# Linear attention by 32-row products with a transposed state; SiLU attention's head outputs packed into one bank

**Profiler page.** One profiled execution on the slowest core, in us unless ns is written; L12 is line 12 of the kernel. 1 busy time (PEld: TensorE's weight loads), 2 busy tenths in 40 slices (PEclk: granted clock), 3 DMA queues, 4 the chain that ended last, 5 costly groups with the idle time before them and its releaser, 6 DMA issues.

```text
span 186.0 us, 2814 instructions; the slowest of 8 cores (185.0 to 186.0 us)
## 1 busy us (share of the span) xinstructions
PE 165.4 (89%) x936; PEld 97.2 (52%) x936; DVE 122.9 (66%) x274; ACT 108.3 (58%) x282; POOL 70.0 (38%) x73
## 2 busy tenths in 40 slices
PE   7986864999898979998998899899899998799992
PEld 2564631334554655542554654465347994356940
DVE  5778999997999999996414463257950024457255
ACT  3169996864888659988669655028544431057200
POOL 1220277868977865793280100012620000117010
PEclk9999699688999999999999999999999999999999
DMA  4999960000010000120003000000000000000000
GB/s 64 292 300 328 329 247 2 2 0 12 15 17 14 13 5 0 28 73 14 0 5 89 24 0 4 0 0 4 0 2 0 0 4 0 4 0 0 0 2 14
DMA packets 6894, 8.85 MB, mean 48 GB/s; under 512 B 2912, under 2 KB 5728, under 8 KB 6624
## 3 DMA queue, kind: packets, MB, share of 16 engines
q1 hardware_dynamic: 6880, 8.68, 15.8%
HBM read 7.24 MB, written 0.07 MB: 39 GB/s over the span
## 4 chain that ended last, share of the span: by engine, by line
PE 47%; DVE 18%; ACT 11%; issue 11%; POOL 7%; DMA 3%; SPq 1%; POOLq 0%; DVEq 0%
PE ps L1415 45%; DVE hst L753 6%; ACT ps L1169 4%; POOL hc L502 3%; DMA w_inner<-pack_inner 3%; ACT hst L1302 1%; DVE relu_u L886 1%; DVE dbu L738 1%; PE ps L1423 1%; POOL att L356 1%; DVE hc L967 1%; DVE xn L616 1%; ACT cbc L1182 1%; DVE stat L601 1%; ACT L1113 1%
## 5 line engine op out<-in xcount | busy, mean ns | idle before, releaser
L502 POOL TENSOR_TENSOR hc<-hst,cbc 128x1024 f32<-128x1024 f32 x14 | 33.0, 2360 | 15.1 <-DVE hst L753 14.4
L1415 PE MATMUL ps<-hc,w_first 128*128 128x512 f32 x64 | 33.2, 643 | 2.1 <-POOL hc L502 2.0
L409 POOL TENSOR_TENSOR rstd<-veps,mhalf 128x2 f32<-128x2 f32 x10 | 7.0, 701 | 72.6 <-DVE veps L611 72.6
L1169 ACT ACTIVATE ps<-delta,acol 128x256 f32<-128x256 f32 x64 | 27.0, 474 | 5.0 <-DVE hst L753 4.7
L738 DVE TENSOR_TENSOR dbu<-du,ps 128x1024 f32<-128x1024 f32 x16 | 19.4, 1219 | 2.1 <-PE ps L1415 1.2
L1415 PE MATMUL ps<-parts 128*128 128x512 bf16 x70 | 19.5, 421 | 1.2 <-DVE parts L624 1.2
L753 DVE TENSOR_TENSOR_SCAN hst<-ps,hst,dbu 128x512 f32<-128x512 f32 x16 | 19.6, 1269 | 0.2
L753 DVE TENSOR_TENSOR_SCAN hst<-ps,dbu 128x512 f32<-128x512 f32 x16 | 19.0, 1211 | 0.0
L1415 PEld LDWEIGHTS ps<-hc,w_first 128*128 128x128 f32 x64 | 11.5, 198 | 13.6 <-issue 8.0
L1415 PE MATMUL ps<-parts,pickb 128*128 128x256 bf16 x64 | 11.5, 286 | 4.7 <-ACT cbc L1182 4.5
L1415 PEld LDWEIGHTS ps<-parts 128*128 128x128 bf16 x70 | 7.2, 107 | 9.9 <-issue 4.3
(11 more groups left out here) (230 smaller groups left out, 330.7 us busy)
## 6 DMA issues: line engine op xcount, KB each, us to landing
w_soft<-pack_soft SPq DMA_DIRECT2D x1, 2060.0 KB, 17.3
w_xatt<-pack_xatt SPq DMA_DIRECT2D x1, 1041.0 KB, 11.5
q_slots<-qparts SPq DMA_DIRECT2D x16, 64.0 KB, 2.6
w_linatt<-pack_linatt SPq DMA_DIRECT2D x1, 897.0 KB, 20.3
w_moe<-pack_moe SPq DMA_DIRECT2D x1, 588.0 KB, 18.8
w_moe<-pack_moe SPq DMA_DIRECT2D x1, 580.0 KB, 21.1
w_mixer<-pack_mixer SPq DMA_DIRECT2D x1, 552.0 KB, 6.7
w_inner<-pack_inner SPq DMA_DIRECT2D x1, 512.0 KB, 5.6
```

The lines of the kernel that those rows point to most:

```text
L409: nc.gpsimd.tensor_tensor(rstd[:, b, :], veps[:, b, :], mhalf[:, :], ALU.pow).then_inc(s["rstd_ready"], 1)
L502: nc.gpsimd.tensor_tensor(hc[:, p % 2], hst[:, 2 * i:2 * i + 2], cbc[:, p % 2].rearrange("p k (o t) -> p k o t", o=1) .to_broadcast([P, 2, ...
L1169: ins = a.activation(ps[:, DA_BANK[k], dh * S + dh:(dh + 1) * S], delta[:, b, dh, dh:S], ACT.Exp, scale=acol[:, dh, n:n + 1])
L1415: return nc.tensor.matmul(out, lhsT, rhs, start=start, stop=stop, **kw)
```

**Old kernel.**

| what | value |
|---|---|
| time, median of 3 runs | 187.97 us (187.79 to 188.18) |
| the profiled execution's own time | 187.8 us |
| span in its profile (core 4, the slowest) | 186.0 us |
| PE busy | 165.4 us (89%) |
| DVE busy | 122.9 us (66%) |
| ACT busy | 108.3 us (58%) |
| POOL busy | 70.0 us (38%) |
| share of the ending chain: PE / DVE / ACT / issue | 47% / 18% / 11% / 11% |

**Reference program.**

```python
# layer 0, cross attention (context of 154 rows)
q, k, v = heads(x @ Wq.T + bq), heads(ctx @ Wk.T + bk), heads(ctx @ Wv.T + bv)
attn = silu(where(mask == 0, -1e9, q @ k.T * 8 ** -0.5))
x = x + merge_heads(attn @ v) @ Wo.T

# layer 1, linear attention (causal), per head h
fq, fk = relu(q @ proj[h]), relu(k @ proj[h])        # 8 -> 64 features
y[t] = fq[t] @ sum(outer(fk[s], v[s]) for s <= t) / (fq[t] @ sum(fk[s] for s <= t) + 1e-6)
x = x + merge_heads(y) @ Wout.T + bout
```

**Change tried.** In the SiLU attention each head's 8 value columns now stand at 8·g inside its strip of 32 and are zero elsewhere, so the four groups add up in one bank without touching each other. One copy to `oT` follows, and one product per tile with Wo, whose rows are put in that order. In the linear attention a head pair's projection is taken from the 32 rows where it is not zero; the products of different row groups go to different banks. The state is held with values on the partitions (weights: the values, 128 x 32; moving: 64 features), copied by ScalarE, turned by two transposes and copied again. One pair of key features of the last full tile, the first pair of the own queries' features and the query bias go from ScalarE to VectorE; the copy of the state goes from VectorE to ScalarE. The scores of the first half are issued before the last features are awaited, the products with the state come before those with the masked scores, and four filler products (`WARM_MASK`) are dropped. The bank assignments change with it.

```diff
-XATT = dict(..., wo=G * P, ...)
+XATT = dict(..., wo=P, ...)
-LIN_F_BANK = (3, 5)
+LIN_F_BANK = (2, 5)
-OWN_F_BANK = (6, 4, 0, 1)
+OWN_K_BANK = (0, 5)
+OWN_Q_BANK = (2, 0)
+ROW_GROUPS = ((0, 1), (2, 3))
+RG = 32
...
@@ VectorE
-                v.tensor_copy(oT[:, g, :], ps[:, VALUE_BANK[g % 2], 0:S]).then_inc(s["xo_ready"], 1)
+                v.tensor_copy(oT[:, :], ps[:, VALUE_BANK[b], 0:S]).then_inc(s["xo_ready"], 1)
...
+            dve.wait_ge(s["lq_psum"], 1)
+            v.tensor_scalar(qT[:, :], ps[:, LIN_Q_BANK, 0:P], la["bqk"][:, 0:1], None, ALU.add).then_inc(s["lq_ready"], 1)
             linear_rows(1)
+            dve.wait_ge(s["lf_psum"], 2 * OWN)
+            v.tensor_scalar(ktok[:, OWN - 1, 512:1024]..., ps[:, LIN_F_BANK[1]:LIN_F_BANK[1] + 2, 0:2 * P],
+                            valid[:, OWN - 1:OWN], 0.0, ALU.mult, ALU.max).then_inc(s["lf_last"], 1)
+            dve.wait_ge(s["own_psum"], 2)
+            v.tensor_scalar(fq[:, 0:4, :]..., ps[:, OWN_Q_BANK[0]:OWN_Q_BANK[0] + 2, 0:2 * P], 0.0, None,
+                            ALU.max).then_inc(s["own_first_q"], 1)
...
-            keep_state()
             for k in range(4):
                 mask_scores(k)
@@ ScalarE
-            key_features(2)
-            for k in range(4):
-                act.wait_ge(s["lf_psum"], 2 * OWN + k + 1)
-                to = fk if k < 2 else fq
-                a.activation(to[:, 4 * (k % 2):4 * (k % 2) + 4, :]..., ps[:, OWN_F_BANK[k], :], ACT.Relu)
+            key_features(2, 1)
+            own_features(fk, 0, OWN_K_BANK[0], 1)
+            own_features(fk, 1, OWN_K_BANK[1], 2)
+            own_features(fq, 1, OWN_Q_BANK[1], 3)
+            act.wait_ge(s["lz_psum"], OWN)
+            a.copy(z_turned[:, :], ps[:, LIN_STATE_BANK, 0:2 * P]).then_inc(s["lz_taken"], 1)
+            act.wait_ge(s["lz_turned"], 1)
+            a.copy(zst.rearrange("p h c -> p (h c)"), ps[:, LIN_STATE_BANK, 2 * P:4 * P]).then_inc(s["lz_ready"], 1)
@@ TensorE, values and silu_output
-                if n >= 2:
-                    pe.wait_ge(s["xo_ready"], n - 1)
...
                 for t in range(TT):
-                    for g in range(G):
-                        ins = mm(ps[:, SILU_OUT_BANK[b], tile_cols(t)], oT[:, g, tile_cols(t)],
-                                 xa["wo"][:, g * P:(g + 1) * P], start=g == 0, stop=g == G - 1, skip_group_check=True)
+                    ins = mm(ps[:, SILU_OUT_BANK[b], tile_cols(t)], oT[:, tile_cols(t)], xa["wo"],
+                             skip_group_check=True)
@@ TensorE, linear attention
             def key_features(c):
+                for pair, groups in enumerate(ROW_GROUPS):
+                    if c:
+                        pe.wait_ge(s["lf_ready"], 2 * (c - 1) + pair + 1)
+                    for k, i in enumerate(groups):
+                        ins = mm(ps[:, LIN_F_BANK[pair] + k, 0:2 * P], kT[feature_rows(i), tile_cols(c)],
+                                 la["proj"][feature_rows(i), i * 2 * P:(i + 1) * 2 * P])
+                    ins.then_inc(s["lf_psum"], 1)
...
+            def own_features(pair, bank, rows, other=None):
+                for at in range(2):
+                    for k, i in enumerate(ROW_GROUPS[pair]):
+                        hp = 2 * i + at
+                        ins = mm(ps[:, bank + k, tile_cols(at)], la["proj"][feature_rows(i), hp * P:(hp + 1) * P],
+                                 rows[feature_rows(i), :], skip_group_check=True)
+                    if other:
...
             def state(c):
-                for hp in range(HP):
-                    ins = mm(ps[:, LIN_STATE_BANK, hp * 64:(hp + 1) * 64], ktok[:, c, hp * P:(hp + 1) * P],
-                             vaug[:, c, 2 * hp:2 * hp + 2, :]..., start=c == 0 and hp == 0, ...)
+                for half in range(2):
+                    for j in range(2):
+                        for i in range(4):
+                            h = 2 * (4 * half + i) + j
+                            ins = mm(ps[32 * i:32 * i + 32, LIN_STATE_BANK, half * P + j * DK:half * P + (j + 1) * DK],
+                                     vaug[:, c, h, :], ktok[:, c, h * DK:(h + 1) * DK], ...)
...
             key_features(0)
             key_features(1)
+            state(0)
+            state(1)
             norm(3, 1)
-            state(0)
             linear_keys(1)
...
             key_features(2)
-            state(1)
-            for k in range(4):
-                if k == 2:
-                    pe.wait_ge(s["lq_ready"], 1)
-                for i in range(4):
-                    hp = 4 * (k % 2) + i
-                    ins = mm(ps[:, OWN_F_BANK[k], tile_cols(i)], la["proj"][:, hp * P:(hp + 1) * P],
-                             kT[:, tile_cols(OWN)] if k < 2 else qT[:, :], skip_group_check=True)
+            own_features(0, OWN_K_BANK[0], kT_own)
+            pe.wait_ge(s["lq_ready"], 1)
+            pe.wait_ge(s["lf_ready"], 2 * OWN - 1)
+            pe.wait_ge(s["lf_last"], 1)
+            own_features(0, OWN_Q_BANK[0], qT, (1, OWN_K_BANK[1], kT_own))
+            pe.wait_ge(s["own_ready"], 1)
+            own_features(1, OWN_Q_BANK[1], qT)
             state(2)
+            own_scores(0)
+            pe.wait_ge(s["lz_taken"], 1)
+            for t in range(2):
+                ins = nc.tensor.transpose(ps[:, LIN_STATE_BANK, (2 + t) * P:(3 + t) * P], z_turned[:, tile_cols(t)],
+                                          ident)
+            ins.then_inc(s["lz_turned"], 1)
+            pe.wait_ge(s["own_ready"], 3)
+            own_scores(1)
             pe.wait_ge(s["lz_ready"], 1)
-            keep_warm(WARM_MASK, LIN_TURN_BANK)
+            for hp in range(HP):
+                ...
+                    mm(ps[32 * i:32 * i + 32, LIN_AV_BANK[j], tile_cols(half)], zst[r, hp, :], fq[r, hp, :],
+                       stop=False, start=half == 0, skip_group_check=True)
@@ host
 def _strips(rows):
-    z[..., :HD] = rows.reshape(rows.shape[:-1] + (H, HD))
+    for h in range(H):
+        at = HD * (h // 4)
+        z[..., h, at:at + HD] = rows[..., h * HD:(h + 1) * HD]
```

More of the change, by code:

```diff
@@ L66 @@
              causal=P, strips=P, pair=2)
-XATT = dict(wq=P, wk=P, bq=1, bk=1, wv=H * 32, bv=H * 32, wo=G * P, ctx=KPAD, ctxr=P)
+XATT = dict(wq=P, wk=P, bq=1, bk=1, wv=H * 32, bv=H * 32, wo=P, ctx=KPAD, ctxr=P)
 MOE0 = dict(wg=E, bg=TT * E, we=E * P, be=P)
@@ L102 @@
 LIN_K_BANK = 0
-LIN_Q_BANK = 1
-LIN_V_BANK = (1, 2)
-LIN_F_BANK = (3, 5)
+LIN_Q_BANK = 4
+LIN_V_BANK = (1, 1)
+LIN_F_BANK = (2, 5)
 LIN_STATE_BANK = 7
-OWN_F_BANK = (6, 4, 0, 1)
+OWN_K_BANK = (0, 5)
+OWN_Q_BANK = (2, 0)
 LIN_SCORE_BANK = (2, 3, 5, 6)
@@ L238, in build @@
         weights = (att[:, 0], att[:, 1], room(hst, 6144, 5, S))
-        oT = sb("oT", [P, G, S])
+        oT = sb("oT", [P, S])
         signs = sb("signs", [P, E])
@@ L256, in build @@
         kT = room(absu, 512, SEQ)
-        zst = room(absu, 0, HP, 64)
+        zst = room(absu, 0, HP, 32)
+        z_turned = room(absu, 256, 2 * P)
         avT = room(expu, 0, 2, 2 * P)
@@ L296, in build @@
             pairs_added shares_added
-            lk_psum lk_ready lq_psum lq_ready lv_psum lv_ready lf_psum lf_ready
-            lz_psum lz_ready ld_psum lsd_ready lav_psum lav_ready lt_psum lo_tok lt2_psum lt2_ready l_out xb_ready
+            lk_psum lk_ready lq_psum lq_ready lv_psum lv_ready lf_psum lf_ready lf_last own_psum own_ready own_first_q
+            lz_psum lz_taken lz_turned lz_ready ld_psum lsd_ready lav_psum lav_ready lt_psum lo_tok lt2_psum lt2_ready l_out xb_ready
             su_psum su_ready kq_psum kq_ready sl_psum mx_ready exps_ready rec_ready weights_ready0 weights_ready1 pads_zeroed
@@ L908, in finish, with outputs @@
                                 [:, tr, :], acc[:, 0, 0, tr, :], ALU.add).then_inc(s["res"], 1)
-            def outputs(b, g):
-                dve.wait_ge(s["xo_psum"], G * b + g + 1)
+            def outputs(b):
+                dve.wait_ge(s["xo_psum"], G * (b + 1))
                 if b:
                     dve.wait_ge(s["x_out"], b)
-                v.tensor_copy(oT[:, g, :], ps[:, VALUE_BANK[g % 2], 0:S]).then_inc(s["xo_ready"], 1)
+                v.tensor_copy(oT[:, :], ps[:, VALUE_BANK[b], 0:S]).then_inc(s["xo_ready"], 1)
             def add_silu(b):
@@ L922, in _ @@
             scaled(1, 1)
-            outputs(0, 0)
             split_queries(1)
-            outputs(0, 1)
-            outputs(0, 2)
-            outputs(0, 3)
+            outputs(0)
             add_silu(0)
@@ L932, in _ @@
             weigh_half(2, 0, 0, 0)
-            outputs(1, 0)
             weigh_half(2, 0, 0, 1)
-            for g in range(1, G):
-                outputs(1, g)
+            outputs(1)
             add_silu(1)
@@ L956, in linear_rows @@
                 v.tensor_tensor(vaug[:, b * TT:(b + 1) * TT, :, 0:HD],
-                                ps[:, LIN_V_BANK[b], 0:S].rearrange("p (t h c) -> p t h c", t=TT, h=H),
```

(138 more changed lines are left out.)

**After the run.** Faster: a run takes 3.3% less time than it did.

The changed kernel takes 182.13 us (median of 4 runs, 180.17 to 182.38) against 187.88 us (187.36 to 188.18) for the kernel before: a ratio of 0.9674, 95% interval 0.9603 to 0.9745. The profiled run took 182.38 us. The ratios leave out executions over 1.5% above the fastest of the same kernel or with one die over 1% longer at a lower clock: among the experiments one with the fillers on 32 rows, one with the dropped fillers put back, and two of the linear part alone, its profiled one among them, so that of this kernel only the timed comparison is used.

The account below looks back on a forecast made before the run. TensorE was taken to bound the kernel in both changed places. Savings of 2.8 us in the SiLU part and 6 us in the linear part made 8.8 us, giving 179.2 us, range 176.8 to 182.2.

Parts of the forecast that it names:

- the 8.8 us of the forecast: Both places together: 2.8 us saved in the SiLU attention and 6 us in the linear attention.
- the likeliest case: Whole kernel: 8.8 us saved, 179.2 us; faster by over 0.2% was given a chance of 0.96.
- the SiLU output products fall from 16 instructions to 4: SiLU attention, each half: 2.05 us of products on TensorE become about 0.5 us; 2.8 us counted for both halves.
- products cost what their weights cost: Linear attention: 118 ns a product with 128 x 128 weights, 64 ns with 64 x 128 on alternate row groups, 39 with 128 x 32.
- at most 1.2 us was forecast: Linear attention: a state step falls from 1.9 to at most 1.2 us, twice or three times on the path.
- the forecast 1.5 to 2 us: Linear attention, own features: 32 instructions, 4.0 us, fall to 1.5 or 2 us if 32-row groups overlap.
- the linear part saves 6 us: Linear attention: the last value product moves from 156.9 to about 151 us, 6 us earlier.
- two of the four masks hide: Linear attention: half 0's scores start early, hiding two masks; state products and fillers leave the end: 1.5 us more.
- the evictions then become the limit: Linear attention, own tile: evictions of 0.60 us each become the limit, about 2.5 us with engines sharing them.
- the rival only: Clock halves from 147 us to the end; without row-group overlap as well, costs 9 us and more, 189 us; slower: 0.03.

**Why the prediction was right, and where it was off.**

The forecast was 179.2 us, range 176.8 to 182.2, faster. The measured 182.13 us lies just inside, 0.07 us below its upper end. The main cause of the gain is what was forecast: TensorE was the bound in both places, and its work there became shorter, by 2.0 us in the SiLU attention and 6.3 us in the linear attention where its clock stayed up, 8.3 us against the 8.8 us of the forecast. The step that missed was to leave the clock out of the likeliest case. It took back 2.5 us for which the sum had no term, so that the time still lies inside the range is in part luck; one of the four runs, with 182.38 us, lies outside.

- **That the SiLU output products fall from 16 instructions to 4 and save 1.4 to 1.5 us in each half, 2.8 us in all: right in kind, too large.** With the SiLU part of the change alone the kernel took 186.45 us, a ratio of 0.9889 (0.9846 to 0.9932), and the part was worth 2.0 us on every core (the stretch went from 46.4 to 44.4 us). The second half gave 1.34 us, the first 0.67: there the next products on TensorE also need weights that ScalarE scales for 2.46 us, and with the output product shorter this ended last. The mis-sized term is the first half's, by 0.7 to 0.8 us; the kernel before already had that work on ScalarE's timeline, ending 0.8 us ahead of the place where the output products ended.
- **That products cost what their weights cost, so that narrow weights and row groups make them overlap: right.** A state step went from 1.89 to 0.65 us, where at most 1.2 us was forecast. The own tile's features went from 3.6 to 2.05 us (core 4 before, core 7 after), just above the forecast 1.5 to 2 us. With the key features of the full tiles made by 128-row products again, two tiles took 3.87 us without a wait, and the linear stretch 21.1 us in the place of 19.3; so their row groups are worth 1.8 us, a piece that the forecast's list of terms does not name.
- **That the linear part saves 6 us, two of the four masks hide and the evictions then become the limit: right in the sum, the evictions in another place.** Where the clock stayed up the stretch went from 25.6 to 19.3 us, 6.3 us less, 6.0 us of it up to the last value product. The masks held the chain that ended last for 0.70 us instead of 1.90. The limit of the evictions was forecast for the own tile, about 2.5 us; there TensorE waited 0.32 us at most, for VectorE, which writes the values there. The new waits stand at the start: TensorE waited 0.87 us for ScalarE behind the first tile's features. The page "TensorEngine Tiling (Array Packing)" of the Trainium skill, section "PSUM Bottleneck", says that after a fourfold speedup of TensorE the copies out of PSUM may become the bottleneck; this trace agrees, with that wait of 0.87 us against none that long before.
- **That the clock might fall to half from 147 us to the end and cost 9 us and more, as the rival only: the step that failed.** A fall did come, earlier and shorter: on five of eight cores of the profiled run it began 1.4 to 5.9 us into the linear attention, lasted 3.4 to 10.2 us and cost 1.0 to 3.6 us. The forecast named it only as the way to 189 us and gave it no price in the sum. With 8 cores it is enough that one is hit for long, as the slowest sets the time. The shorter work alone would have given 187.9 - 2.0 - 6.3 = 179.6 us; the falls are the other 2.5 us.
- **What makes it fall.** Six filler products in TensorE's waits at the start of the linear attention, none wider than 32 rows, left no fall in it on any of the eight cores of a profiled run and brought the kernel to a ratio of 0.9557 (0.9514 to 0.9600), 179.6 us; one of its four executions, left out of this ratio, still took 185.44 us, with one core at a mean clock of 0.944. The same on 128 rows left one core of eight, which fell ahead of the first filler, and gave 0.9585 (0.9535 to 0.9634). With the four fillers put back that the change had dropped, which stand 10 us later, five of eight cores still fell. Taken together, behind the first new wait three cores of eight fell in the changed kernel and four of eight with the dropped fillers put back; with that wait filled (on 32 or on 128 rows) or closed by 128-row key features it was none of 24. The mean granted clock over all cores says the same without a trace: 0.971 to 0.975 in the four executions of the changed kernel, 0.977 to 0.987 in the eight with fillers in the waits. So the runs put the later falls down to TensorE's waits on evictions, and neither to the narrow products nor to the dropped fillers. The page "TensorE: Matmul & The Clock Gate" of the Trainium skill, section "A second HAM failure mode: psum-queue depth-cycling", describes short idles between groups of matmuls that make the clock go back and forth between its two rates; the trace agrees in kind, with gaps of 0.87 and 0.29 us ahead of a fall to 0.50 that lasted 10.2 us, on the slowest core, where it came once.
- **What stays open.** Some falls began 1.4 to 1.8 us into the stretch, ahead of the first new wait: on two cores after the change, and on one core each with the 128-row fillers, with 128-row key features and with the dropped fillers put back. They were not seen in that place on the eight cores of the kernel before nor on the eight of the SiLU part alone, in one profiled run of each. TensorE has waits of up to 0.6 us just ahead, in all these kernels. Why it falls there in one and not in the other wasn't tried. The chip as a cause of the later falls is not excluded either: the kernels with the new waits filled or closed ran on one chip, the one with the dropped fillers put back on another, and the changed kernel was not run again beside them. What speaks against it is that the kernel before had the same mean granted clock on both, 0.983 over seven executions on each.

**What to carry to other kernels.**

When a change makes TensorE's products shorter than the evictions they wait for, sum the work and then price the waits as well: look at the granted clock around the new gaps, and on a multi-core program count the slowest core, not the median one. Filler products pay where the new gaps open, not where the old ones were, and they may be narrow. A shorter operation on one engine gives its full saving only where nothing else that the next step needs ends within that saving; read that in the timeline of the other engines before the term is put down twice.

**What the runs showed of the hardware.**

- Filler products on 32 rows (3 of 512 columns, bf16, in 0.80 us) kept the granted clock up as well as those on 128 rows (3 in 0.82 us): in one profile of each, no core of eight against one of eight, ahead of the fillers, fell, and the times at 187.88 us of before are 179.6 and 180.1 us, with overlapping intervals.
- With gaps of at most 0.9 us between groups of products the granted clock fell from 1.00 to 0.50 and stayed there for 3.4 to 10.2 us. On the slowest core PE was busy for the whole of nine of the ten microseconds behind the fall. The same program on eight cores fell at different places, on three of them not at all.
- What a fall costs differs with the kernel and the place: 3.4 us at half rate cost 1.0 us in the changed kernel (core 0) and 1.6 us with 128-row key features (22.7 against 21.1 us); 10.2 us cost 3.6 us.
- Float32 products of 128 x 32 weights over 64 columns took 20 ns an instruction when four column groups took turns (32 in 0.65 us), against 118 ns with 128 x 128 weights.
